# Moving the third tile's turns, residual and projection ahead of the last half of the last values

## The chip, the cores and the metric

The kernel runs on one core of one Trainium2 chip. The metric is device time in microseconds (us), the median of repeated executions. TensorE is PE in the profile (its weight loads are the row PEld), VectorE is DVE, ScalarE is ACT, GpSimd is POOL and SyncE is SP.

## What is computed

One graph attention layer over 512 targets and 512 neighbours with 128 features in 8 heads of 16, a residual and a layer norm:

```python
msg = h_neigh[None, :, :] + E[edge_types]
q = (h_target @ Wq.T + bq).reshape(Bt, H, DH)
k = (msg @ Wk.T + bk).reshape(Bt, Bn, H, DH)
v = (msg @ Wv.T + bv).reshape(Bt, Bn, H, DH)
scores = jnp.einsum('bhd,bnhd->bhn', q, k) / np.sqrt(DH).astype(np.float32)
mask = adjacency[:, None, :] == 0
attn = jax.nn.softmax(jnp.where(mask, -1000000000.0, scores), axis=-1)
attn = jnp.where(mask, 0.0, attn)
out = jnp.einsum('bhn,bnhd->bhd', attn, v).reshape(Bt, d)
x = _layernorm(x + (out @ Wo.T + bo), axis=-1)
```

The edge types are the adjacency itself, so that each neighbour that counts has edge type 1, and one message per neighbour is enough.

## The kernel before, in words

The 512 targets are four tiles of 128. A macro is one tile with four of the eight heads, so there are eight macros, 0 to 7 (LASTM is 7), and tile i is macros 2i and 2i+1. The four heads of a macro lie in four strips of 32 partitions.

Each macro goes through these steps. `units` (L521) computes raw scores by rows, and DVE takes their masked maxima (L412). `mask_scores` (L578) and `scores` (L594) compute the transposed, masked scores less that maximum; ACT takes the exponential (`exp`, L293), and POOL zeroes what is masked (L260). `values` (L614) multiplies the probabilities with the values: 4 tiles of neighbours by 4 heads, 16 instructions in the program and 32 in the trace, since each float32 matmul is two passes. A row of `values` is 128x32 weights, a quarter of the array's columns, and the four heads of one step run side by side. Its result is transposed: features by targets, with the sum of the probabilities as a 17th row of each head.

The tail of a tile has these steps, which the change and the prediction speak of:

- `copy_o(m)` copies macro m's sum out of PSUM (L297 on ACT, L451 on DVE), and raises `o_copied[m]`.
- `turn_o(part)` (L625) transposes macros back to targets by features on PE, one instruction and one pass each. `o_turned` is raised once a part.
- `normalise(part)` on DVE takes the reciprocals of the sums (L440) and multiplies (L443).
- `turn_back(part)` (L637) transposes the tile again on PE, one pass a tile; `copy_back(part)` (L302 on ACT, L456 on DVE) copies it out.
- `residual(part)` (L642) and `project(part)` (L660) add x and the output projection in PSUM, two passes each a tile.
- `moments(part)` (L463, L466), `deviation(part)` (L355, ACT), `invert_deviation(part)` (L471) and `finish(i)` (L475) are the layer norm; SP sends each part out (L229).

The parts (PARTS) are tiles 0 and 1 together, tile 2 (macros 4 and 5; the "third tile", part 1) and tile 3 (macros 6 and 7, part 2). Every engine works off its own instructions in the order in which the program lists them, written out by hand; semaphores join the engines. What sets the order around the change are the last lines of each engine's block: L725 to L738 on PE, L492 to L506 on DVE, L358 to L363 on ACT.

Of the kernel before, what the change touches and what calls it, by code (L numbers as in the profile page):

```python
# [18 lines left out]
NT = BN // P  # L19
# [22 lines left out]
LASTM = MACROS - 1  # L42
# [3 lines left out]
PARTS = [range(0, 2), range(2, 3), range(3, 4)]  # L46
# [16 lines left out]
def attention_kernel(nc, kin, qin, vin, bv, adj, adj_t, out):  # L63
    with ExitStack() as ctx:
        def sb(name, shape, dt=F32):
            return ctx.enter_context(nc.sbuf_tensor(name, shape, dt))
# [29 lines left out]
        ident32 = sb("ident32", [P, P])  # L96
# [6 lines left out]
        o_sb = sb("o_sb", [P, MACROS, P])  # L103
# [31 lines left out]
        summed = sem("summed")  # L135
        o_copied = [sem(f"o_copied{m}") for m in range(MACROS)]
        o_turned, inverted, o_ready = sem("o_turned"), sem("inverted"), sem("o_ready")
# [23 lines left out]
        def tile(i):  # L161
            return slice(P * i, P * (i + 1))
# [22 lines left out]
        turn_bank = [slot(LASTM), ps_u[0], ps_u[3]]  # L185
# [81 lines left out]
        def _(act):  # L267
# [27 lines left out]
            def copy_o(m):  # L295
                act.wait_ge(summed, m + 1)
                nc.scalar.activation(o_sb[:, m, :], sum_of(m), ACT.Identity, bias=guard[:]).then_inc(o_copied[m], 1)  # L297

            def copy_back(part):
                tiles = PARTS[part]  # L300
                act.wait_ge(back_turned, part + 1)
                nc.scalar.activation(o_back[:, tiles.start:tiles.stop, :],  # L302
                                     back_bank[part][:, 0:P * len(tiles)].rearrange("p (i b) -> p i b", b=P),
                                     ACT.Copy).then_inc(back_ready[part], 1)
# [47 lines left out]
            def deviation(part):  # L352
                tiles = slice(PARTS[part].start, PARTS[part].stop)
                act.wait_ge(aggregated, tiles.stop)
                nc.scalar.activation(std[:, tiles, :], mean_var[:, tiles, 1:2], ACT.Sqrt,  # L355
                                     bias=eps[:]).then_inc(std_ready, 1)

            copy_o(LASTM)  # L358
            deviation(0)
            copy_back(1)  # L360
            copy_back(2)
            deviation(1)
            deviation(2)  # L363

        @block.vector
        def _(dve):
# [67 lines left out]
            def normalise(part):  # L434
                tiles = PARTS[part]
                ms = slice(2 * tiles.start, 2 * tiles.stop)
                n = ms.stop - ms.start
                dve.wait_ge(o_turned, part + 1)
                turned = turn_bank[part][:, 0:P * n].rearrange("p (m g j) -> p m g j", m=n, g=QUAD)
                nc.vector.reciprocal(r_denom[:, ms, :], turned[:, :, :, DH]).then_inc(inverted, 1)  # L440
                dve.wait_ge(inverted, part + 1)
                out_ = o_norm[:, tiles.start:tiles.stop, :, :].rearrange("p i (q g) d -> p (i q) g d", q=2)
                nc.vector.tensor_tensor(out_, turned[:, :, :, 0:DH],  # L443
                                        r_denom[:, ms, :].rearrange("p m (g o) -> p m g o", o=1)
                                                         .broadcast_to(list(out_.shape)),
                                        ALU.mult).then_inc(o_ready, 1)

            def copy_o(m):
                dve.wait_ge(guard_ready, QUAD)
                dve.wait_ge(summed, m + 1)  # L450
                nc.vector.tensor_scalar(o_sb[:, m, :], sum_of(m), guard[:], None, ALU.add).then_inc(o_copied[m], 1)  # L451
# [8 lines left out]
            def moments(part):  # L460
                dve.wait_ge(projected, part + 1)
                for i in PARTS[part]:
                    nc.vector.bn_stats(stats[:, i, :], out_of(i)).then_inc(stats_ready, 1)  # L463
                for i in PARTS[part]:
                    dve.wait_ge(stats_ready, i + 1)
                    nc.vector.bn_aggr(mean_var[:, i, :], stats[:, i, :]).then_inc(aggregated, 1)  # L466

            def invert_deviation(part):
                tiles = slice(PARTS[part].start, PARTS[part].stop)
                dve.wait_ge(std_ready, part + 1)  # L470
                nc.vector.reciprocal(rstd[:, tiles, :], std[:, tiles, :]).then_inc(rstd_ready, 1)  # L471

            def finish(i):
                dve.wait_ge(rstd_ready, part_of(i) + 1)
                nc.vector.tensor_scalar(y_sb[:, i, :], out_of(i), mean_var[:, i, 0:1], rstd[:, i, :],  # L475
                                        ALU.subtract, ALU.mult).then_inc(y_ready, 1)
# [15 lines left out]
            copy_o(5)  # L492
            copy_back(0)
            copy_o(6)
            moments(0)
            normalise(1)
            normalise(2)
            invert_deviation(0)
            finish(0)
            finish(1)  # L500
            moments(1)
            moments(2)
            invert_deviation(1)
            finish(2)
            invert_deviation(2)
            finish(3)  # L506

        @block.tensor
        def _(pe):
# [87 lines left out]
                        if t == NT - 1:  # L597
                            last.then_inc(scored[g], 1)

            def values(m):  # L600
                q = m % 2
                if m < 4:
                    pe.wait_ge(unit_maxed[0], m + 4)
                elif m == 4:
                    pe.wait_ge(unit_maxed[1], MACROS)
                else:
                    exp_done(LASTM - 1, [3, 0, 1][m - 5])
                pe.wait_ge(exped, QUAD * (m + 1))
                pe.wait_ge(pool_masked, done_by(POOL_HEADS, m))
                if done_by(DVE_HEADS, m):  # L610
                    pe.wait_ge(dve_masked, done_by(DVE_HEADS, m))
                for t in range(NT):
                    for g in range(QUAD):
                        last = nc.tensor.matmul(sum_of(m)[strip(g), :], v_ones[:, t, QUAD * q + g, :],  # L614
                                                probs[:, m, g, t, :], start=(t == 0), stop=(t == NT - 1))
                last.then_inc(summed, 1)

            def turn_o(part):
                if part == 0:
                    pe.wait_ge(unit_maxed[0], MACROS)  # L620
                else:
                    exp_done(LASTM, [0, 1][part - 1])
                for n, m in enumerate(range(2 * PARTS[part].start, 2 * PARTS[part].stop)):
                    pe.wait_ge(o_copied[m], 1)
                    last = nc.tensor.transpose(turn_bank[part][:, tile(n)], o_sb[:, m, :], ident32[:])  # L625
                last.then_inc(o_turned, 1)

            def turn_back(part):
                pe.wait_ge(o_ready, part + 1)
# [14 lines left out]
            def residual(part):  # L644
                pe.wait_ge(xb_ready, 1)
                if part == 0:
                    pe.wait_ge(shifted, len(TURNED))
                elif part == 1:
                    pe.wait_ge(o_copied[6], 1)
                else:  # L650
                    exp_done(LASTM, 2)
                add_residual(PARTS[part].start)

            def project(part):
                pe.wait_ge(back_ready[part], 1)
                for i in PARTS[part]:

                    if i > PARTS[part].start:
                        add_residual(i)
                    last = nc.tensor.matmul(out_of(i), o_back[:, i, :], vin_sb[:, D:2 * D], start=False, stop=True,  # L660
                                            skip_group_check=True)
                last.then_inc(projected, 1)
# [39 lines left out]
            for t in range(NT):  # L702
                last = nc.tensor.matmul(ps_s[1][:, tile(t)], msg[:, tile(t)], vin_sb[:, 0:D], start=True, stop=True)  # L703
            last.then_inc(v_proj, 1)
            mask_scores(0)
            for p in range(2, MACROS):
                units(p, [0, 1])
                scores(p - 2, [2, 3])
                units(p, [2, 3])
                scores(p - 2, [0, 1])  # L710
                if p == 2:
                    turn_peaks(1)
                if p == 3:
                    pe.wait_ge(v_ready, 1)
                    pe.wait_ge(ones_ready, 1)
                if p == LASTM:
                    turn_o(0)
                if p >= 3:
                    values(p - 3)
                mask_scores(p - 1)  # L720
# [4 lines left out]
            values(5)  # L725
            turn_back(0)
            values(6)
            residual(0)
            project(0)
            values(LASTM)  # L730
            turn_o(1)
            turn_o(2)
            turn_back(1)
            residual(1)
            residual(2)
            turn_back(2)
            project(1)
            project(2)  # L738


# [31 lines left out]
```

## Time and profile before

| what | value |
|---|---|
| median of 3 runs | 52.37 us (52.26 to 52.46) |
| time of the profiled execution | 52.51 us |
| span of that execution in the trace | 50.7 us |
| PE busy | 44.8 us, 88% |
| DVE busy | 32.5 us, 64% |
| ACT busy | 30.6 us, 60% |
| POOL busy | 23.6 us, 46% |
| mean granted TensorE clock | 0.991 |

The span is what the trace covers; the profiled execution's own time is 1.81 us more, and lies 0.14 us above the median of the runs. A PE matmul's record overlaps with those of the next ones, since passes are pipelined, so that what a pass takes of PE's time is read from the distance between starts, not from its duration.

### The profile page before, as it was taken

Reading aid. Unit: us, or ns where it says so; the run is one execution under the profiler, and the core shown is the slowest. Engines: PE = TensorE matmul, PEld = TensorE weight load, DVE = VectorE, ACT = ScalarE, POOL = GpSimd, SP = SyncE. Lnnn points to the kernel's source line nnn. Section 1 sums busy time; section 2 is a strip of 40 time slices with the busy share of each in tenths; the row PEclk is TensorE's granted clock in tenths of the full one; section 3 lists DMA queues with packets and bytes.
Section 4 is the critical chain, followed back from the end, with each engine's and each line's share of the span. In section 5 each row is a group of like instructions: output and inputs, shape, how many; then the busy total and the mean of one; then the engine's idle time right before and its main releaser. Section 6 shows DMA issues by size and latency. Waiting matters only on the chain.

```text
span 50.7 us, 1779 instructions
## 1 busy us (share of the span) xinstructions
PE 44.8 (88%) x689; PEld 32.7 (65%) x689; DVE 32.5 (64%) x114; ACT 30.6 (60%) x62; POOL 23.6 (46%) x26
## 2 busy tenths in 40 slices
PE   0999977999999999999999999999999989989200
PEld 0328827555769488699698786997566758757000
DVE  3511629955944998969989969999301062559840
ACT  0056802826143999969959959696249899144400
POOL 4700000086018396896948919939958290000000
PEclk9999999999999999999999999999999999999996
DMA  0498997995000011110010110100000000000311
GB/s 0 88 359 229 249 315 220 362 375 208 27 13 0 0 7 1 1 1 13 0 1 1 1 20 0 1 0 13 0 0 0 13 0 0 0 0 0 103 52 52
DMA packets 6087, 3.46 MB, mean 68 GB/s; under 512 B 3136, under 2 KB 5440, under 8 KB 6080
## 3 DMA queue, kind: packets, MB, share of 16 engines
q1 hardware_dynamic: 5360, 2.64, 19.3%
q10 hardware_dynamic: 720, 0.72, 4.4%
q8 instruction: 5, 0.08, 0.7%
q14 instruction: 2, 0.02, 0.1%
HBM read 3.08 MB, written 0.26 MB: 66 GB/s over the span
## 4 chain that ended last, share of the span: by engine, by line
PE 73%; DMA 12%; DVE 4%; ACT 3%; ACTq 2%; issue 1%
PE ps_s L594 21%; PE ps_u L521 13%; DMA qin_sb<-qin 12%; PE ps_u L614 10%; PE ps_s L578 6%; PE ps_s L614 4%; PE ps_s L518 4%; ACT probs L293 2%; PE ps_s L703 2%; PE ps_u L625 2%; PE ps_s L515 2%; DVE y_sb L475 2%; PE ps_u L550 2%; PE ps_u L578 1%; PE ps_u L637 1%
## 5 line engine op out<-in xcount | busy, mean ns | idle before, releaser
L412 DVE CUSTOM_DVE_ANT_0 masked<-ps_u,mask_max 128x512 bf16<-128x512 f32 x32 | 20.5, 687 | 3.5 <-PE ps_u L521 1.4
L260 POOL TENSOR_TENSOR probs<-probs,adj_t_sb 128x512 int32<-128x512 int32 x15 | 18.8, 1274 | 6.6 <-ACT probs L293 6.6
L521 PE MATMUL ps_u<-k_sb,q_sb 32*128 32x512 f32 (+1 forms) x80 | 16.4, 534 | 0.0
L293 ACT ACTIVATE probs<-ps_s 128x512 f32<-128x512 f32 x25 | 13.2, 599 | 4.9 <-PE ps_s L594 4.6
L594 PE MATMUL ps_s<-q_sb,k_sb 32*128 32x128 f32 x160 | 9.9, 281 | 0.0
L594 PEld LDWEIGHTS ps_s<-q_sb,k_sb 32*128 32x128 f32 x160 | 8.7, 186 | 0.4 <-issue 0.4
L521 PEld LDWEIGHTS ps_u<-k_sb,q_sb 32*128 32x128 f32 x80 | 5.9, 184 | 2.9 <-issue 2.1
L244 POOL TENSOR_SCALAR mask_t<-adj_t_sb 128x512 bf16<-128x512 int32 x1 | 1.9, 1930 | 8.0 <-DMA adj_t_sb<-adj_t 8.0
L614 PE MATMUL ps_u<-probs,v_ones 128*32 128x128 f32 x160 | 5.4, 276 | 0.0
L594 PE MATMUL ps_s<-qs,k_sb 32*128 32x128 f32 x72 | 5.2, 279 | 0.0
L594 PEld LDWEIGHTS ps_s<-qs,k_sb 32*128 32x128 f32 x72 | 4.6, 186 | 0.4 <-DVE qs L424 0.4
L614 PEld LDWEIGHTS ps_u<-probs,v_ones 128*32 128x32 f32 x160 | 4.1, 109 | 0.7 <-issue 0.2
L512 PE MATMUL ps_u<-zeros 128*128 128x512 bf16 x6 | 2.7, 630 | 1.2 <-DVE zeros L367 1.2
L518 PE MATMUL ps_s<-qin_sb 128*128 128x128 f32 (+1 forms) x8 | 2.8, 443 | 0.6 <-DMA qin_sb<-qin 0.6
L578 PE MATMUL ps_s<-mask_t,ident 128*128 128x512 bf16 x10 | 3.4, 385 | 0.0
L614 PE MATMUL ps_s<-probs,v_ones 128*32 128x128 f32 x96 | 3.2, 276 | 0.0
L275 ACT ACT_TABLE_LOAD x1 | 1.3, 1283 | 3.1 <-issue 3.1
L515 PE MATMUL ps_s<-kin_sb 128*128 128x256 f32 (+1 forms) x8 | 3.0, 482 | 0.0
L451 DVE TENSOR_SCALAR o_sb<-ps_s,guard 128x128 f32<-128x128 f32 x2 | 0.7, 350 | 3.3 <-PE ps_s L614 3.3
L431 DVE SCALAR_TENSOR_TENSOR probs<-mask_t,ps_s 128x512 f32<-128x512 bf16 x4 | 2.7, 685 | 0.1
L614 PEld LDWEIGHTS ps_s<-probs,v_ones 128*32 128x32 f32 x96 | 2.4, 109 | 0.4 <-ACT probs L293 0.2
L518 PEld LDWEIGHTS ps_s<-qin_sb 128*128 128x128 f32 x8 | 1.6, 225 | 1.6 <-DMA qin_sb<-qin 1.0
(84 smaller groups left out, 54.2 us busy)
## 6 DMA issues: line engine op xcount, KB each, us to landing
adj_sb<-adj SPq DMA_DIRECT2D x4, 256.0 KB, 8.4
adj_t_sb<-adj_t SPq DMA_DIRECT2D x2, 512.0 KB, 8.8
q_sb<-peak SPq DMA_DIRECT2D x20, 0.5 KB, 2.0
qin_sb<-qin ACTq DMA_DIRECT2D x1, 256.0 KB, 6.2
kin_sb<-kin ACTq DMA_DIRECT2D x1, 194.0 KB, 2.9
qin_sb<-qin SPq DMA_DIRECT2D x1, 129.5 KB, 2.7
kin_sb<-kin SPq DMA_DIRECT2D x1, 128.0 KB, 2.9
vin_sb<-vin ACTq DMA_DIRECT2D x1, 128.0 KB, 6.7
```

The costliest lines, as they stand in the source:

```text
L244: nc.gpsimd.tensor_scalar(mask_t[:, :, tile(i)], adj_t_sb[:, :, tile(i)], 0.0, -BIG, ALU.is_equal, ALU.mult).then_inc(mask_t_ready[i], 1)
L260: nc.gpsimd.tensor_tensor(p, p, adj_t_sb[:, :, tile(m // 2)], ALU.mult).then_inc(pool_masked, 1)
L293: nc.scalar.activation(to, s, ACT.Exp, scale=SCALE).then_inc(exped, 1)
L412: nc.vector.tensor_tensor_reduce(masked[:, g, :], bank_of(m, g)[:], mask_max[:, m // 2, :], 1.0, FLOOR, ALU.add, ALU.max, to).then_inc(uni ...
L431: nc.vector.scalar_tensor_tensor(probs[:, m, g, :, :], mask_t[:, :, tile(m // 2)], BIG, s, ALU.add, ALU.min).then_inc(dve_masked, 1)
L512: nc.tensor.matmul(ps_u[0][:], zeros[:, 0:P], zeros[:], start=True, stop=True)
L515: nc.tensor.matmul(to, w_k[q], rhs, start=True, stop=True).then_inc(k_proj, 1)
L518: nc.tensor.matmul(to, w_q[q], x_t[:, cols], start=True, stop=True).then_inc(q_proj, 1)
L521: return nc.tensor.matmul(bank_of(m, g)[:, cols], q_sb[strip(g), m % 2, tile(m // 2)], k_sb[strip(g), m % 2, cols], start=True, stop=True)
L578: nc.tensor.matmul(score_bank(m, g)[:], ident[:], mask_t[:, :, tile(m // 2)], start=True, stop=False, skip_group_check=True)
L594: last = nc.tensor.matmul(score_bank(m, g)[:, tile(t)], k_sb[strip(g), q, tile(t)], shifted_q[strip(g), :], start=not by_pe(m, g), stop=Tr ...
L614: last = nc.tensor.matmul(sum_of(m)[strip(g), :], v_ones[:, t, QUAD * q + g, :], probs[:, m, g, t, :], start=(t == 0), stop=(t == NT - 1))
```

## The change

On PE, the tail's order is new. `turn_o` now takes the macros that it turns. Macros 4 and 5 are turned right behind `values(6)`, ahead of part 0's residual and projection. Macro 6 is turned ahead of `values(7)`. `values(7)` is cut in two halves (neighbour tiles 0 and 1, then 2 and 3), with `turn_back(1)` and `residual(1)` between them. `project(1)` comes right behind the second half, and macro 7 is turned behind it. On DVE, `normalise(1)` goes ahead of part 0's moments, and part 1's moments and `finish(0)` ahead of `normalise(2)`. On ACT, `copy_back(1)` and `deviation(0)` go ahead of `copy_o(7)`, and `deviation(1)` ahead of `copy_back(2)`. No arithmetic is added or removed.

```diff
@@ scalar
+            copy_back(1)
+            deviation(0)
             copy_o(LASTM)
-            deviation(0)
-            copy_back(1)
+            deviation(1)
             copy_back(2)
-            deviation(1)
             deviation(2)
@@ vector
             copy_o(6)
+            normalise(1)
             moments(0)
-            normalise(1)
+            invert_deviation(0)
+            moments(1)
+            finish(0)
             normalise(2)
-            invert_deviation(0)
-            finish(0)
             finish(1)
-            moments(1)
-            moments(2)
             invert_deviation(1)
             finish(2)
+            moments(2)
             invert_deviation(2)
             finish(3)
@@ tensor
+            def values_of(m, ts):
+                q = m % 2
+                for t in ts:
                     for g in range(QUAD):
                         last = nc.tensor.matmul(sum_of(m)[strip(g), :], v_ones[:, t, QUAD * q + g, :],
                                                 probs[:, m, g, t, :], start=(t == 0), stop=(t == NT - 1))
+                return last
...
                 if p == LASTM:
-                    turn_o(0)
+                    turn_o(0, range(4)).then_inc(o_turned, 1)
...
             values(6)
+            turn_o(1, [4, 5]).then_inc(o_turned, 1)
             residual(0)
             project(0)
-            values(LASTM)
-            turn_o(1)
-            turn_o(2)
+            turn_o(2, [6])
+            values_ready(LASTM)
+            values_of(LASTM, range(0, 2))
             turn_back(1)
             residual(1)
+            values_of(LASTM, range(2, NT)).then_inc(summed, 1)
+            project(1)
+            turn_o(2, [7]).then_inc(o_turned, 1)
             residual(2)
             turn_back(2)
-            project(1)
             project(2)
```

`values_ready(m)` holds the waits that stood at the head of `values(m)`, and the waits of `turn_o` are as before.

The first place is PE, from behind `values(6)` to the last projection, before (L642 is the residual, L660 the projection, L614 `values(7)`, L625 `turn_o`, L637 `turn_back`):

```order
L642 MATMUL ps_u<-ident,xb 128x128
L660 MATMUL ps_u<-vin_sb,o_back 128x128
L614 MATMUL ps_s<-probs,v_ones 32x128 [waits pool_masked,dve_masked,exped]
L614 MATMUL ps_s<-probs,v_ones 32x128 x15
L625 MATMUL ps_u<-ident,o_sb 128x128 [waits o_copied4,exped]
L625 MATMUL ps_u<-ident,o_sb 128x128 [waits o_copied5]
L625 MATMUL ps_u<-ident,o_sb 128x128 [waits o_copied6,exped]
L625 MATMUL ps_u<-ident,o_sb 128x128 [waits o_copied7]
L637 MATMUL ps_u<-ident,o_norm 128x128 [waits back_ready0,o_ready]
L642 MATMUL ps_s<-ident,xb 128x128 [waits o_copied6,xb_ready]
```

The same place on PE in the changed kernel (L631 is `turn_o`, L616 `values`, L644 `turn_back`, L649 the residual, L667 the projection), from the turns of macros 4 and 5 on, with part 0's projection left out between the two pieces:

```order
L616 MATMUL ps_s<-probs,v_ones 32x128 x15
L631 MATMUL ps_u<-ident,o_sb 128x128 [waits o_copied4,exped]
L631 MATMUL ps_u<-ident,o_sb 128x128 [waits o_copied5]
L649 MATMUL ps_u<-ident,xb 128x128 [waits shifted,xb_ready]
```

```order
L631 MATMUL ps_u<-ident,o_sb 128x128 [waits o_copied6,exped]
L616 MATMUL ps_s<-probs,v_ones 32x128 [waits pool_masked,dve_masked,exped]
L616 MATMUL ps_s<-probs,v_ones 32x128 x7
L644 MATMUL ps_u<-ident,o_norm 128x128 [waits back_ready0,o_ready]
L649 MATMUL ps_s<-ident,xb 128x128 [waits o_copied6,xb_ready]
L616 MATMUL ps_s<-probs,v_ones 32x128 x8
L667 MATMUL ps_s<-vin_sb,o_back 128x128 [waits back_ready1]
L631 MATMUL ps_u<-ident,o_sb 128x128 [waits o_copied7,exped]
```

Three turns, a turn back and a residual, which stood behind the last instruction of `values(7)`, now stand ahead of it, and `values(7)` is two runs of matmuls instead of one.

The second place is DVE, from the part 0 statistics to the last tile's normalising (L440 and L443), before:

```order
L466 BN_AGGR mean_var<-stats 128x2 [waits stats_ready] x2
L440 RECIPROCAL r_denom<-ps_u 128x8 [waits o_turned]
L443 TENSOR_TENSOR o_norm<-ps_u,r_denom 128x128 [waits inverted]
L440 RECIPROCAL r_denom<-ps_u 128x8 [waits o_turned]
L443 TENSOR_TENSOR o_norm<-ps_u,r_denom 128x128 [waits inverted]
```

The same place in the changed kernel:

```order
L466 BN_AGGR mean_var<-stats 128x2 [waits stats_ready] x2
L471 RECIPROCAL rstd<-std 128x2 [waits std_ready]
L463 BN_STATS stats<-ps_s 128x6 [waits projected]
L466 BN_AGGR mean_var<-stats 128x2 [waits stats_ready]
L475 TENSOR_SCALAR y_sb<-ps_u,mean_var,rstd 128x128 [waits rstd_ready]
L440 RECIPROCAL r_denom<-ps_u 128x8 [waits o_turned]
L443 TENSOR_TENSOR o_norm<-ps_u,r_denom 128x128 [waits inverted]
```

The last tile's reciprocal now stands behind the third tile's statistics, with their wait for its projection, and behind the first tile's finish.

## Rows read from the trace of the kernel before

**Rows 1.** Chain that ended last, in order of time: start us, us, what

```profile
40.94 0.41 PE ps_u L637 x2
41.35 1.01 PE ps_s L614 x32
...
43.45 1.01 PE ps_s L614 x32
44.46 0.38 PE ps_u L625 x2
```

**Rows 2.** Timeline of PE in narrow windows, `values(6)` to the turns: start us, us, instruction

```profile
42.29 0.38 PE L642 MATMUL ps_u<-ident,xb 128*128 128x128 f32 x1
...
42.50 0.28 PE L642 MATMUL ps_u<-ident,xb 128*128 128x128 f32 x1
...
43.06 0.39 PE L660 MATMUL ps_u<-vin_sb,o_back 128*128 128x128 f32 x2
43.38 0.32 PE L614 MATMUL ps_s<-probs,v_ones 128*32 128x128 f32 x4
...
44.16 0.29 PE L614 MATMUL ps_s<-probs,v_ones 128*32 128x128 f32 x4
44.39 0.33 PE L625 MATMUL ps_u<-ident,o_sb 128*128 128x128 f32 x1
```

**Rows 3.** Timeline of PE in narrow windows, the four turns of `turn_o(0)`

```profile
33.96 0.66 PE L625 MATMUL ps_u<-ident,o_sb 128*128 128x128 f32 x4
...
34.12 0.49 PE L625 MATMUL ps_u<-ident,o_sb 128*128 128x128 f32 x3
...
34.23 0.38 PE L625 MATMUL ps_u<-ident,o_sb 128*128 128x128 f32 x2
34.54 0.32 PE L614 MATMUL ps_u<-probs,v_ones 128*32 128x128 f32 x4
```

**Rows 4.** Timeline of PE in narrow windows, the last tile's turn, turn back and projection

```profile
44.95 0.33 PE L625 MATMUL ps_u<-ident,o_sb 128*128 128x128 f32 x1
...
46.07 0.27 PE L637 MATMUL ps_s<-ident,o_norm 128*128 128x128 f32 x1
...
46.71 0.49 PE L660 MATMUL ps_s<-vin_sb,o_back 128*128 128x128 f32 x2
```

**Rows 5.** Timeline, DVE, the tail; in square brackets idle time and releaser

```profile
42.50 0.35 DVE L451 TENSOR_SCALAR o_sb<-ps_s,guard 128x128 f32<-128x128 f32 x1 [0.69 <-PE ps_s L614]
...
43.48 0.50 DVE L463 BATCH_NORM_STATS2 stats<-ps_u 128x6 f32<-128x128 f32 x2 [0.63 <-PE ps_u L660]
43.90 0.30 DVE L466 BATCH_NORM_AGGREGATE mean_var<-stats 128x2 f32<-128x6 f32 x2
...
45.32 0.21 DVE L440 RECIPROCAL r_denom<-ps_u 128x8 f32<-128x8 f32 x1
...
45.56 0.29 DVE L443 TENSOR_TENSOR o_norm<-ps_u,r_denom 128x128 f32<-128x128 f32 x1
...
47.24 0.30 DVE L463 BATCH_NORM_STATS2 stats<-ps_s 128x6 f32<-128x128 f32 x1
47.57 0.18 DVE L466 BATCH_NORM_AGGREGATE mean_var<-stats 128x2 f32<-128x6 f32 x1
47.67 0.13 DVE L471 RECIPROCAL rstd<-std 128x1 f32<-128x1 f32 x1
...
47.84 0.41 DVE L475 TENSOR_SCALAR y_sb<-ps_s,mean_var,rstd 128x128 f32<-128x128 f32 x1
48.17 0.15 DVE L471 RECIPROCAL rstd<-std 128x1 f32<-128x1 f32 x1
48.35 0.41 DVE L475 TENSOR_SCALAR y_sb<-ps_s,mean_var,rstd 128x128 f32<-128x128 f32 x1
```

**Rows 6.** Timeline, ACT: the copy of macro 7's sum, then the standard deviation of tile 3

```profile
44.52 0.37 ACT L297 ACTIVATE o_sb<-ps_s,guard 128x128 f32<-128x128 f32 x1 [1.23 <-PE ps_s L614]
...
47.79 0.29 ACT L355 ACTIVATE std<-mean_var,eps 128x1 f32<-128x1 f32 x1 [0.27 <-DVE mean_var L466]
```

More of the change, by code:

```diff
@@ L598, in scores, with values_ready @@
                             last.then_inc(scored[g], 1)
-            def values(m):
-                q = m % 2
+            def values_ready(m):
                 if m < 4:
@@ L611, in values @@
                     pe.wait_ge(dve_masked, done_by(DVE_HEADS, m))
-                for t in range(NT):
+            def values_of(m, ts):
+                q = m % 2
+                for t in ts:
                     for g in range(QUAD):
@@ L615, in values, with turn_o @@
                                                 probs[:, m, g, t, :], start=(t == 0), stop=(t == NT - 1))
-                last.then_inc(summed, 1)
-            def turn_o(part):
+                return last
+            def values(m):
+                values_ready(m)
+                values_of(m, range(NT)).then_inc(summed, 1)
+            def turn_o(part, ms):
                 if part == 0:
@@ L622, in turn_o @@
                     exp_done(LASTM, [0, 1][part - 1])
-                for n, m in enumerate(range(2 * PARTS[part].start, 2 * PARTS[part].stop)):
+                for m in ms:
                     pe.wait_ge(o_copied[m], 1)
-                    last = nc.tensor.transpose(turn_bank[part][:, tile(n)], o_sb[:, m, :], ident32[:])
-                last.then_inc(o_turned, 1)
+                    last = nc.tensor.transpose(turn_bank[part][:, tile(m - 2 * PARTS[part].start)], o_sb[:, m, :],
+                                               ident32[:])
+                return last
             def turn_back(part):
```

## The prediction

> **What bounds the kernel now.** I read the chain of work that ended last first. From 40.94 us to the turns at 44.46 us it names PE alone, piece against piece [rows 1]: the turn back of part 0, the values of macro 6, part 0's residual and projection, the values of macro 7. Then it becomes a relay of single short instructions, PE, ACT and DVE in turn, up to the last finish, and the output transfer. So the tail has two stretches. In the first PE is the bound, and whatever is put ahead of the last values pass is paid in full. In the second PE is mostly waiting, and what stands there on PE is hidden. The reader should hold one instant in mind, the end of macro 7's values, 44.46 us: its last group of four starts at 44.16 and takes 0.29 to 0.30 [rows 2].
>
> Second, the timeline of PE in narrow windows, read by the distances between starts. A warm pass of 128 columns takes 0.11 us: the pass at 42.50 and the one five later, at 43.06 [rows 2]. A group of four strips of values takes 0.11 too, 43.38 to 44.16 being seven steps. A turn takes 0.16 us if it is the first of its run and 0.11 after that (33.96, 34.12, 34.23) [rows 3]. Where PE goes from a group of values to full-width work, the distance is 0.23 (44.16 to 44.39); a first residual pass is followed by its second only 0.21 later (42.29, 42.50); and from the last full-width pass, which starts at 43.17 (43.06 and 0.11), to the next values it is 0.21 [rows 2].
>
> Third, the relay behind the last values. The copy of macro 7's sum runs on ACT from 44.52 to 44.89 [rows 6], its turn on PE from 44.95 to 45.28 [rows 4], the reciprocal on DVE starts at 45.32 and the product ends at 45.85 [rows 5], the turn back starts at 46.07, the projection at 46.71 and ends at 47.20 [rows 4], the statistics start at 47.24, the last finish ends at 48.76 [rows 5]. The remaining 1.94 us of the span are the transfer and what closes it. The third tile costs this relay very little today: its turns lie in the shadow of macro 7's copy, its product is over before the reciprocal at 45.32, its projection (0.21 for two warm-started passes) is over before 46.71.
>
> **The change, part by part.** First, what comes ahead of the last values:
>
> - The turns of macros 4 and 5 take the residual's place at 42.29. The second comes 0.16 later, the residual another 0.11 later, and the residual's cold step of 0.21 becomes 0.11: 0.16 + 0.11 - 0.10 = 0.17 us.
> - The turn of macro 6 is one more step of a run: 0.11 us. Its input is there: DVE copies it from 42.50 to 42.85 [rows 5].
> - The cut in macro 7's values. Between the fourth and the fifth group there is now 0.11. There will be 0.23 to the turn back, 0.16 to the residual, 0.11 to its second pass and 0.21 to the values: 0.71, so 0.60 us more.
>
> Together 0.88 us, and macro 7's values end at 45.34. The bounds: six bare passes of 0.11 are 0.66 (two turns, a turn, a turn back, two residual passes, no price for the switches); if each inserted piece starts as cold as the pass at 42.29, about 1.10. I take 0.88, as every step in it has its own row.
>
> The switches are where a page bears on it. The rows show 0.12 lost going from strips to full width and 0.10 going back [rows 2], and the cut adds one of each. The Trainium skill, page "TensorEngine Tiling (Array Packing)", section Key Properties, says that a change of tiling mode drains TensorE, which speaks against cutting the values in two; the trace agrees that something is lost at each switch, but the turn's record starts at 44.39, 0.06 ahead of the end of the last group, so it is no whole drain here. With a whole one, each of the two new switches would cost 0.06 to 0.07 more and the sum below would be 1.20 in place of 1.07.
>
> Second, what follows the end of the values at 45.34. Undisturbed, the last tile's reciprocal starts 0.86 behind it, as now (44.46 to 45.32): at 46.20. But on DVE the third tile's statistics, and the first tile's finish, now stand ahead. The projection of part 1 starts 0.23 behind the last group's start (45.04), at 45.27. Two passes from cold take 0.49 [rows 4], to 45.76, and DVE starts 0.04 later, 45.80. From the statistics to their aggregate is 0.33 (47.24, 47.57), to the next instruction 0.10 (47.67), and a finish holds DVE for 0.33 (47.84 to 48.17) [rows 5]. So the reciprocal starts at 46.56, not 46.20: **0.36 us** of waiting. Bounds: nothing, if projection and copy run together better than I reckon; 0.50, if the statistics start 0.14 later.
>
> Third, what the relay gains. The two residual passes that today stand between the product (45.85) and the turn back are gone or done earlier. The turn back could start at 45.89 and, at 0.33 cold, end at 46.22 and not at 46.34: 0.12 us. At the end tile 2's finish no longer stands in front of the last reciprocal, which could start at 48.12 (the deviation ends at 48.08 [rows 6]) and not at 48.17: 0.05 us. Bounds: nothing, and 0.17.
>
> What I cost at nothing, with its cover. ACT's copy back and deviation of part 0 stand ahead of macro 7's copy. The turn back of part 1 starts at 43.66 + 0.33 + 0.23 = 44.22 and ends by 44.55; the two ACT instructions, each near 0.29, are over by about 45.15, and macro 7's copy is wanted at 45.40. That cover is 0.25; without it each 0.1 is paid. On DVE, normalise(1) takes the idle time between 42.85 and the statistics at 43.48 [rows 5], now 43.65. The aggregates of part 0 end at 44.20 today and about 44.37 then. Finish 1, the inversion and finish 2 come behind the last product (about 47.1) and are over before the statistics at 48.35. Macro 7's turn stands behind part 1's projection on PE, which is issued by 45.5, ahead of the end of the copy at 45.77. SP's third transfer is issued 0.5 behind its second at the least, as now.
>
> The sum: 0.88 + 0.36 - 0.12 - 0.05 = **+1.07 us**. Against the profiled execution, 52.51 us, that is 53.58. The profiled one lies 0.14 above the median of the runs, 52.37, so the forecast is **53.44 us**, 2.0% slower.
>
> **Rivals.** *DVE keeps up.* The PE part is paid, but the third tile's statistics and the finish are done when macro 7's turn arrives. 0.88 - 0.17 = +0.71: 53.08 us. For it: the two meet within 0.36, and the copy on ACT may itself be late. Against it: DVE's order puts 0.76 us of work behind a projection that cannot start before the last values are issued.
>
> *Everything is dearer.* Inserted pieces start cold (1.10), DVE waits 0.50, the relay gains nothing: +1.60, 53.97 us. For it: five of the inserted pieces carry waits of their own, and the ACT cover is thin.
>
> *The inserted work costs PE nothing, and the kernel is not slower.* The values leave three quarters of the array's columns idle in each strip, and weight loads run ahead of matmuls; if full-width pieces slipped in between the groups, the last values would end at 44.46 as before, the third tile would be out of the relay and the relay would gain 0.17: 52.20 us. It decides once the insertion costs under 0.17 with no DVE wait. Against it: all starts in rows 2 and 3 are strung in program order with no overlap, 0.11 apart at best. A gain over 0.26 would need more yet, from a shorter last transfer.
>
> **How the numbers follow.** My forecast has 0.62, DVE in time 0.15, dearer 0.17, hidden 0.06. A measurement of this kernel can tell about 0.5%, 0.26 us, from no change. Of the hidden case I put 0.04 within it and 0.02 below; all others are slower: 0.94. The range: DVE in time with bare passes is 0.66 - 0.17 = +0.49, 52.86; dearer is 53.97. I take 52.9 to 54.0, which leaves out the hidden case and the tails of these.
>
> **What the profile after would show.** Macro 7's values in two runs with 0.7 us between the start of the fourth and the fifth group; the last group starting near 45.04; ACT's copy near 45.40, released by PE and not late behind its deviation; the last tile's reciprocal near 46.56, directly behind a finish and more than 0.3 behind the end of its turn; the last finish ending near 49.8. Wrong on the first step if the last group starts before 44.8; wrong on the second if the reciprocal follows the turn by 0.04.

## The result, and the profile after

| | before | changed |
|---|---|---|
| median of 4 runs | 52.31 us (52.23 to 52.46) | 53.45 us (53.0 to 53.72) |
| ratio, 95% interval | | 1.0205 (1.013 to 1.0279) |
| profiled execution, own time and span | 52.51, 50.7 | 53.72, 51.9 |

The changed kernel is slower by 2.0%. Medians here and below are of all timed runs; ratios are of the means of the fast runs alone, those within 1.5% of their kernel's fastest. The two profiles differ in the tail, and by 0.15 us ahead of it. PE's timeline there, read in narrow windows, answers to [rows 2] and [rows 4] (L631 is now the turn, L649 the residual, L616 the values, L644 the turn back, L667 the projection):

```profile
42.43 0.33 PE L631 MATMUL ps_u<-ident,o_sb 128*128 128x128 f32 x1
...
42.71 0.28 PE L649 MATMUL ps_u<-ident,xb 128*128 128x128 f32 x1
...
43.60 0.27 PE L631 MATMUL ps_u<-ident,o_sb 128*128 128x128 f32 x1
...
44.15 0.29 PE L616 MATMUL ps_s<-probs,v_ones 128*32 128x128 f32 x4
44.38 0.33 PE L644 MATMUL ps_u<-ident,o_norm 128*128 128x128 f32 x1
...
44.54 0.28 PE L649 MATMUL ps_s<-ident,xb 128*128 128x128 f32 x1
...
44.86 0.32 PE L616 MATMUL ps_s<-probs,v_ones 128*32 128x128 f32 x4
...
45.44 0.38 PE L667 MATMUL ps_s<-vin_sb,o_back 128*128 128x128 f32 x1
...
46.09 0.30 PE L631 MATMUL ps_u<-ident,o_sb 128*128 128x128 f32 x1 [0.16 <-ACT o_sb L297]
```

The fourth group of macro 7's values starts at 44.15 and the fifth at 44.86: 0.71 us, where there was 0.11. No row of PE shows a wait between the pieces up to 45.44, so all of it is added. Behind it, the timeline of DVE and ACT answers to [rows 5] and [rows 6]:

```profile
40.99 0.35 DVE L451 TENSOR_SCALAR o_sb<-ps_s,guard 128x128 f32<-128x128 f32 x1 [2.58 <-PE ps_s L616]
...
44.92 0.29 ACT L355 ACTIVATE std<-mean_var,eps 128x2 f32<-128x2 f32 x1
...
45.57 0.37 ACT L297 ACTIVATE o_sb<-ps_s,guard 128x128 f32<-128x128 f32 x1 [0.37 <-PE ps_s L616]
45.96 0.30 DVE L463 BATCH_NORM_STATS2 stats<-ps_s 128x6 f32<-128x128 f32 x1 [0.56 <-PE ps_s L667]
...
46.29 0.18 DVE L466 BATCH_NORM_AGGREGATE mean_var<-stats 128x2 f32<-128x6 f32 x1
46.39 0.38 DVE L475 TENSOR_SCALAR y_sb<-ps_u,mean_var,rstd 128x128 f32<-128x128 f32 x1
...
46.69 0.20 DVE L440 RECIPROCAL r_denom<-ps_u 128x8 f32<-128x8 f32 x1
...
49.36 0.16 DVE L471 RECIPROCAL rstd<-std 128x1 f32<-128x1 f32 x1 [0.36 <-ACT std L355]
49.56 0.41 DVE L475 TENSOR_SCALAR y_sb<-ps_s,mean_var,rstd 128x128 f32<-128x128 f32 x1
```

Macro 7's turn ends at 46.39 (46.09 and 0.30), and its reciprocal starts at 46.69: DVE comes out of the third tile's statistics at 46.39, and then issues the first tile's finish, which holds it for 0.30. The copy on ACT, in the row at 45.57, waited for PE alone; the two ACT instructions that now stand ahead of it were over at 45.21.

The two profiles do not start the tail at the same time. The first row above, DVE's copy of macro 5's sum, is ahead of the first instruction that the change moves, and it starts 0.15 us later than in the kernel before (the load of the queries' input on the chain is 0.15 us longer, 6.35 against 6.20, see changed_again):

```profile
40.84 0.35 DVE L451 TENSOR_SCALAR o_sb<-ps_s,guard 128x128 f32<-128x128 f32 x1 [2.58 <-PE ps_s L614]
```

I therefore read the tail by a stretch of its own, from the start of that copy to the end of the last finish: 7.92 us before (48.76 - 40.84), 8.98 us changed (49.97 - 40.99), +1.06. With the 0.15 ahead of it, that is the whole 1.21 between the two profiled executions. Beside the copy itself, the stretch splits into four pieces, and the table below gives them for every kernel: up to the start of ACT's copy of macro 7's sum (PE's part); from that copy's end to the end of macro 7's turn; from there to the last reciprocal; from there to the last finish (the relay).

### The profile page after: what moved, and what is told of

It is laid out like the page before. It is cut to its first block, busy times and chain, and to the rows that moved or that the text cites. A ratio compares the mean times of both kernels' runs of the same rounds, so it can differ in the third digit from the quotient of the medians.

```text
span 51.9 us, 1780 instructions
## 1 busy us (share of the span) xinstructions
PE 44.9 (86%) x689; PEld 32.5 (63%) x689; DVE 32.5 (63%) x114; ACT 30.6 (59%) x62; POOL 23.6 (45%) x26
## 4 chain that ended last, share of the span: by engine, by line
PE 72%; DMA 12%; DVE 4%; ACT 3%; ACTq 2%; issue 1%
PE ps_s L594 20%; PE ps_u L521 13%; DMA qin_sb<-qin 12%; PE ps_u L616 10%; PE ps_s L578 5%; PE ps_s L616 4%; PE ps_s L518 4%; ACT probs L293 2%; PE ps_s L710 2%; PE ps_u L631 2%; PE ps_s L667 2%; PE ps_s L515 2%; PE ps_u L550 2%; PE ps_u L578 1%; DVE y_sb L475 1%
## 5 line engine op out<-in xcount | busy, mean ns | idle before, releaser
L616 PE MATMUL ps_u<-probs,v_ones 128*32 128x128 f32 x160 | 5.4, 276 | 0.0
L616 PEld LDWEIGHTS ps_u<-probs,v_ones 128*32 128x32 f32 x160 | 4.1, 109 | 0.7 <-issue 0.2
L616 PE MATMUL ps_s<-probs,v_ones 128*32 128x128 f32 x96 | 3.5, 277 | 0.0
L616 PEld LDWEIGHTS ps_s<-probs,v_ones 128*32 128x32 f32 x96 | 2.4, 109 | 0.6 <-issue 0.2
```

## The experiments

Each row is one profiled execution. The copy itself takes 0.37 in all of them. Medians and ratios are of the timed runs, ratios against the kernel before on the same chip. Its medians there were 52.29 beside finish0_late, stats1_late, no_cut and cut_three, 52.22 beside residual1_ahead, residual1_cut, turns_ahead and shadow, and 52.33 beside the others.

| kernel | PE's part | turn | DVE wait | relay | stretch | median | ratio, 95% interval |
|---|---|---|---|---|---|---|---|
| before | 3.68 | 0.39 | 0.04 | 3.44 | 7.92 | 52.31 | |
| changed | 4.58 | 0.45 | 0.30 | 3.28 | 8.98 | 53.45 | 1.0205 (1.013 to 1.0279) |
| changed_again | 4.59 | 0.44 | 0.31 | 3.28 | 8.99 | 53.3 | 1.0284 (1.0213 to 1.0354) |
| finish0_late | 4.59 | 0.44 | 0.04 | 3.29 | 8.73 | 53.22 | 1.0217 (1.0128 to 1.0307) |
| stats1_late | 4.58 | 0.44 | 0.04 | 3.48 | 8.91 | 53.1 | 1.0258 (1.0189 to 1.0327) |
| no_cut | 4.37 | 0.44 | 0.31 | 3.28 | 8.77 | 53.28 | 1.0281 (1.022 to 1.0341) |
| cut_three | 4.91 | 0.45 | 0.30 | 3.29 | 9.32 | 53.77 | 1.0347 (1.027 to 1.0424) |
| finish0_one_wait | 4.59 | 0.38 | 0.07 | 3.26 | 8.67 | 53.02 | 1.0235 (1.0179 to 1.0292) |
| three_undone | 4.37 | 0.38 | 0.07 | 3.27 | 8.46 | 52.85 | 1.0118 (1.0066 to 1.017) |
| residual1_ahead | 3.91 | 0.38 | 0.04 | 3.36 | 8.06 | 52.31 | 1.0054 (1.0008 to 1.01) |
| residual1_cut | 4.23 | 0.39 | 0.03 | 3.37 | 8.39 | 52.78 | 1.012 (1.0046 to 1.0193) |
| turns_ahead | 3.97 | 0.44 | 0.04 | 3.33 | 8.15 | 52.58 | 1.0103 (1.0051 to 1.0155) |
| shadow | 3.68 | 0.44 | 0.04 | 3.34 | 7.87 | 52.09 | 1.0001 (0.9953 to 1.005) |
| shadow_one_wait | 3.68 | 0.38 | 0.04 | 3.37 | 7.84 | 51.76 | 0.9986 (0.9932 to 1.0039) |

The intervals are about 0.5 to 0.9% wide to each side, 0.24 to 0.47 us, as large as most prices looked for here; the one stretch that was taken twice repeats to 0.01 us (changed, changed_again). So where a step is told by tenths, the trace tells it. The times bear out only that everything put ahead of the last values is slower; they do not order the close rows (no_cut has a higher ratio than stats1_late, and the shorter stretch). No ratio is below what its stretch gives, and some are well above it, by up to 1.2% in no_cut (1.0281, where 0.85 of 52.3 us is 1.016); its medians, 53.28 and 52.29, give 1.019. The tails do not explain that excess, and its cause stays open.

**finish0_late: is it DVE's order that holds the last reciprocal?**

```diff
             moments(1)
-            finish(0)
             normalise(2)
+            finish(0)
             finish(1)
```

> The changed kernel with one edit: on VectorE the first tile's finish stands behind the last tile's normalising and not ahead of it. Theory (two separate prices: PE insertion 0.88, DVE wait about 0.3): the last reciprocal starts 0.04 us behind the end of macro 7's turn, about 0.9 behind the end of the last values group, and the time is 0.26 us below the changed kernel's, about 53.2 (ratio to before 1.015). Rival (DVE's order is not what holds the reciprocal): it stays 0.3 behind the turn, and the time is unchanged at 53.45.

The DVE wait went from 0.30 to 0.04, and nothing else moved by more than 0.01: 8.98 to 8.73. In the timeline of DVE of finish0_late the reciprocal stands 0.13 behind the aggregate, no longer behind a finish:

```profile
45.34 0.18 DVE L466 BATCH_NORM_AGGREGATE mean_var<-stats 128x2 f32<-128x6 f32 x1
45.47 0.21 DVE L440 RECIPROCAL r_denom<-ps_u 128x8 f32<-128x8 f32 x1
```

The theory holds in the trace. The times do not show the gain: the ratio, 1.0217, lies between the two that were measured for the changed kernel, 1.0205 and 1.0284.

**stats1_late: the statistics too.**

```diff
-            moments(1)
-            finish(0)
             normalise(2)
+            moments(1)
+            finish(0)
...
-            deviation(1)
             copy_back(2)
+            deviation(1)
```

> As finish0_late, and the third tile's statistics too stand behind the last tile's normalising on VectorE; on ScalarE the last copy back goes ahead of the third tile's deviation. Theory: the finish alone held the reciprocal, the statistics are issued in time, so nothing further is gained: within 0.1 us of finish0_late, 53.2. Rival (the statistics and their wait for the projection are the hold): 0.2 us or more below finish0_late.

The reciprocal gained nothing further, as expected, but the stretch came out at 8.91 and not near 8.73. The relay behind the reciprocal rose from 3.29 to 3.48. DVE's timeline of stats1_late shows where:

```profile
47.45 0.15 DVE L471 RECIPROCAL rstd<-std 128x1 f32<-128x1 f32 x1
...
47.64 0.41 DVE L475 TENSOR_SCALAR y_sb<-ps_s,mean_var,rstd 128x128 f32<-128x128 f32 x1
47.96 0.29 DVE L463 BATCH_NORM_STATS2 stats<-ps_s 128x6 f32<-128x128 f32 x1
```

The last projection ended at 47.73, and its statistics started at 47.96 instead of 47.77, right behind tile 2's finish at 47.64. The third tile's statistics pushed its whole chain back until it met the last tile's. (The edit also swaps two instructions on ACT; DVE shows no idle time from 46.41 to 47.64, so its own order is enough for the delay.) Where the statistics stand in finish0_late, they are in nobody's way. The 0.18 misses the theory's 0.1, and not by the rival: both looked at the reciprocal alone.

**no_cut: the price of cutting the values.**

```diff
             values_ready(LASTM)
-            values_of(LASTM, range(0, 2))
             turn_back(1)
             residual(1)
-            values_of(LASTM, range(2, NT)).then_inc(summed, 1)
+            values_of(LASTM, range(0, NT)).then_inc(summed, 1)
```

> The changed kernel with macro 7's values in one run: turn back and residual of the third tile stand ahead of all of it. Theory (each cut costs two switches on PE, 0.12 and 0.10): 0.27 us below the changed kernel, about 53.2, from the turn of macro 6 to the last values group 0.27 less. Rival 1 (a switch costs nothing, only passes do): unchanged, 53.45. Rival 2 (a switch is a whole drain): 0.35 to 0.4 below.

PE's part fell by 0.21, from 4.58 to 4.37. So the switches are not free (rival 1), and they cost less than a whole drain (rival 2). The 0.06 short of the expected 0.27 is the residual's second pass, in PE's timeline of no_cut in narrow windows:

```profile
43.13 0.28 PE L644 MATMUL ps_u<-ident,o_norm 128*128 128x128 f32 x1
43.24 0.34 PE L649 MATMUL ps_s<-ident,xb 128*128 128x128 f32 x1
...
43.42 0.28 PE L649 MATMUL ps_s<-ident,xb 128*128 128x128 f32 x1
43.62 0.32 PE L616 MATMUL ps_s<-probs,v_ones 128*32 128x128 f32 x4
```

It starts 0.18 behind the first and not 0.11. The weight loads are late already ahead of it: the turn back's starts 0.17 behind that of macro 6's turn, where loads within the run are 0.11 apart:

```profile
42.91 0.14 PEld L631 LDWEIGHTS ps_u<-ident,o_sb 128*128 128x128 f32 x1
43.08 0.14 PEld L644 LDWEIGHTS ps_u<-ident,o_norm 128*128 128x128 f32 x1
```

Why is open.

**cut_three: one more cut.**

```diff
             values_of(LASTM, range(0, 2))
             turn_back(1)
+            values_of(LASTM, range(2, 3))
             residual(1)
-            values_of(LASTM, range(2, NT)).then_inc(summed, 1)
+            values_of(LASTM, range(3, NT)).then_inc(summed, 1)
```

> The changed kernel with macro 7's values cut in three: the turn back stands behind two neighbour tiles, the residual behind the third, the same passes otherwise. Theory (0.12 and 0.10 a pair of switches and a cold second residual pass): 0.27 us above the changed kernel, 53.7, all of it between the fourth and the last values group. Rival 1 (switches free): unchanged. Rival 2 (whole drain): 0.4 above.

PE's part rose by 0.33, between my 0.27 and the rival's 0.4. The narrow windows of PE of cut_three give every step:

```profile
43.34 0.29 PE L616 MATMUL ps_s<-probs,v_ones 128*32 128x128 f32 x4
43.57 0.33 PE L644 MATMUL ps_u<-ident,o_norm 128*128 128x128 f32 x1
...
43.83 0.32 PE L616 MATMUL ps_s<-probs,v_ones 128*32 128x128 f32 x4
...
43.96 0.29 PE L616 MATMUL ps_s<-probs,v_ones 128*32 128x128 f32 x4
44.18 0.38 PE L649 MATMUL ps_s<-ident,xb 128*128 128x128 f32 x1
...
44.40 0.28 PE L649 MATMUL ps_s<-ident,xb 128*128 128x128 f32 x1
44.60 0.32 PE L616 MATMUL ps_s<-probs,v_ones 128*32 128x128 f32 x4
```

From strips to full width it is 0.23 and 0.22; back, behind a warm pass, 0.20; but from a lone turn back to the values 0.26, as its own cold start (0.16 in place of 0.11) comes on top of the switch. That 0.05 I had left out, and with it the sum is 0.32. The full-width pass starts 0.06 to 0.07 before the record of the last group ends (43.63, 44.25), as in the kernel before. The ends of matmul records are modelled, so this alone does not refute a whole drain, and 0.33 lies between both theories; residual1_cut below decides it. Each switch is worth 0.09 to 0.12.

**residual1_ahead and residual1_cut: two passes and a cut, on the kernel before.**

```diff
+            residual(1)
             values(LASTM)
...
             turn_back(1)
-            residual(1)
```

> The kernel before with one edit: the third tile's residual (two passes) stands ahead of macro 7's values. Theory (PE is the bound up to the last values; the relay behind them has 0.12 us to gain once the residuals no longer stand in front of the last turn back): +0.22 - 0.12 = +0.10 us, 52.4. Rival (full-width passes slip in at no cost): -0.12, 52.2.

```diff
+            values_ready(LASTM)
+            values_of(LASTM, range(0, 2))
+            residual(1)
+            values_of(LASTM, range(2, NT)).then_inc(summed, 1)
-            values(LASTM)
...
             turn_back(1)
-            residual(1)
```

> As residual1_ahead, but the residual stands between the two halves of macro 7's values. Theory: 0.23 + 0.21 + 0.21 in place of 0.11, so +0.54 - 0.12 = +0.42 us on the kernel before, 52.75, and 0.32 above residual1_ahead. Rival 1 (switches free): like residual1_ahead. Rival 2 (whole drain): 0.45 above it.

PE's part rose by 0.23 and 0.55, for 0.22 and 0.54 expected, and the relay gave back 0.08 and 0.07, for 0.12. So the stretches came out at +0.14 and +0.47, for +0.10 and +0.42. They stand 0.33 apart, for 0.32 expected and 0.45 with a whole drain: that rival falls. The rival that full-width passes slip in free would have PE's part unchanged: it falls too.

**turns_ahead: the turns alone.** The turns of macros 4, 5 and 6 stand where the changed kernel has them, the rest as before.

```diff
             values(6)
+            turn_o(1, [4, 5]).then_inc(o_turned, 1)
             residual(0)
             project(0)
+            turn_o(2, [6])
             values(LASTM)
-            turn_o(1)
-            turn_o(2)
+            turn_o(2, [7]).then_inc(o_turned, 1)
```

> The kernel before with the turns of macros 4, 5 and 6 ahead of macro 7's values, where the changed kernel has them, and everything else as before. Theory: the last values end 0.28 us later, the relay behind them gains 0.12 since the residuals are over before the last product: +0.16 us, 52.5. Rival (the third tile's turns are what the relay pays for, and taking them out gives back more than they cost): 52.1 or less.

PE's part rose by 0.29 (0.28 expected), and the relay gave back 0.11. But the stretch came out at +0.23, not +0.16: macro 7's turn ended 0.44 behind its copy, and not 0.39. The same 0.05 to 0.06 is in the changed kernel and every other so far that turns macros 6 and 7 in two calls. In such a kernel the turn of macro 7 repeats the wait on the last exponential, which the turn of macro 6 has waited for.

**finish0_one_wait: the second wait.**

```diff
-                else:
+                elif ms[0] != LASTM:
                     exp_done(LASTM, [0, 1][part - 1])
```

> As finish0_late, and the turn of macro 7 no longer repeats the wait on the exponential that the turn of macro 6 has waited for; its only wait is the copy. Theory: two waits on one PE instruction start it 0.11 us behind the copy's end, one wait 0.06; the turn ends 0.39 instead of 0.45 behind the copy, and the stretch from macro 5's copy to the last finish falls from 8.73 to 8.67. Rival (the later turn comes from PE having gone cold, not from the second wait): 0.45 and 8.73 as before.

The turn ended 0.38 behind the copy, and the stretch was 8.67, as expected. The PE weight load of the turn shows it. In finish0_late, timeline of ACT and of PE's weight loads:

```profile
44.62 0.37 ACT L297 ACTIVATE o_sb<-ps_s,guard 128x128 f32<-128x128 f32 x1 [0.37 <-PE ps_s L616]
...
45.10 0.14 PEld L631 LDWEIGHTS ps_u<-ident,o_sb 128*128 128x128 f32 x1 [0.32 <-issue]
```

and in finish0_one_wait:

```profile
44.96 0.37 ACT L297 ACTIVATE o_sb<-ps_s,guard 128x128 f32<-128x128 f32 x1 [0.37 <-PE ps_s L616]
...
45.38 0.14 PEld L631 LDWEIGHTS ps_u<-ident,o_sb 128*128 128x128 f32 x1 [0.26 <-ACT o_sb L297]
```

The load starts 0.11 behind the copy's end (44.99) with two waits, and 0.05 (45.33) with one. The releaser reads "issue" in the first, and the copy in the second, which fits PE still working off the other wait; that reading is argued, the 0.06 for the removed wait is shown. The weight loads had paused for as long in both (0.32, and 0.26 up to the earlier start), so the rival, a cold PE, falls.

**three_undone: do the prices add up?** The edits of no_cut, finish0_late and the single wait together.

> The changed kernel with three edits together: no cut in macro 7's values, the first tile's finish behind the last tile's normalising, one wait on macro 7's turn. Theory (prices add up): 8.98 - 0.21 - 0.25 - 0.06 = 8.46 us for the stretch, still 0.54 above the kernel before, which is the price of the passes put ahead of the last values; ratio to before about 1.010. Rival (the three overlap, since the third tile's statistics take the reciprocal's place once the others are gone): 8.55 or more.

8.46, to the hundredth, with a little luck: the relay took 3.27 and not 3.29, and the DVE wait is 0.07 and not 0.04, since the third tile's aggregate now holds the reciprocal by 0.03, the rival in small. The ratio is 1.0118 (1.0066 to 1.017), for 1.010 expected. What is left above the kernel before, 0.54, is 0.69 of work on PE (3.68 to 4.37), less the 0.17 that the relay gives back, and 0.02 elsewhere.

**shadow and shadow_one_wait: keep what is free.** Nothing stands ahead of the last values; the relay alone is reordered.

```diff
             values(LASTM)
-            turn_o(1)
-            turn_o(2)
-            turn_back(1)
-            residual(1)
+            turn_o(1, [4, 5]).then_inc(o_turned, 1)
+            turn_o(2, [6])
             residual(2)
+            turn_o(2, [7]).then_inc(o_turned, 1)
+            residual(1)
+            turn_back(1)
             turn_back(2)
```

> The kernel before with nothing put ahead of the last values: behind them, the last tile's residual fills the time of ScalarE's copy of macro 7 (between the turns of 6 and 7), and the third tile's residual stands ahead of its turn back. Theory: only what is in that shadow is free; the last turn back starts 0.05 behind its product instead of 0.22, the time falls by 0.12 us, 52.2 (ratio 0.9975). Rival (the relay is set by other waits): no gain, or 0.05 lost to a later turn of macro 7.

> As shadow (nothing ahead of the last values, the last residual in the shadow of macro 7's copy), with the one wait on macro 7's turn. Theory: shadow took 7.87 us for the stretch against 7.92 before; 0.06 of its gain of 0.12 was lost to the second wait, so 7.81 now, 0.11 below before, a ratio of 0.998 that the times may not resolve. Rival (cold PE): 7.87.

PE's part is back at 3.68. In shadow the relay gains 0.10 of the expected 0.12, and the later turn of macro 7 takes back 0.05, as the rival had it: 7.87, not 7.80. With the one wait it is 7.84: 0.03 above what I expected, since the relay took 3.37 and not 3.34. In the trace this beats both kernels, by 0.08 and 1.14 us. The ratio, 0.9986 (0.9932 to 1.0039), does not tell it from the kernel before.

**changed_again: what scatters.**

> The changed kernel itself once more, beside the others on one chip. From DVE's copy of macro 5's sum to the end of the last finish it took 8.98 us, the kernel before 7.92. Expected: 8.98 within 0.03, and a ratio to before of 1.020. If the stretch holds and only the total scatters, the scatter lies ahead of the changed part.

The stretch repeats to 0.01, and the profiled execution took 52.93 us against 53.72: 0.79 less. Of that, 0.82 lies ahead of the copy of macro 5 (40.17 against 40.99). The chain in order of time names one piece, the load of the queries' input, in the changed kernel

```profile
1.63 6.35 DMA qin_sb<-qin
```

and in changed_again

```profile
1.64 5.53 DMA qin_sb<-qin
```

The 0.82 is that transfer, the same instruction in the same place, and what follows it on the chain keeps its distances. So the difference of these two profiled executions comes from the start of the kernel, not from the tail that the change rewrites. Over all fourteen profiles, macro 5's copy starts at 40.70 to 40.99 in the four where this load takes 6.05 us or more, and at 40.03 to 40.53 in the other ten; in six of them it is not on the chain at all. For the timed runs, which have no trace, it is likely and not shown. The ratio, 1.0284, misses the expected 1.020, which lies just below its interval, while the first measurement has it inside.

## Why the prediction held, and where it did not

The forecast was 53.44 us and +1.07 on the profiled execution; the median is 53.45, and the stretch grew by 1.06. The agreement of the medians to a hundredth is luck: they differ by 1.14, and the kernel before came out 0.06 below the 52.37 that the forecast was built on; the interval of the ratio spans 0.8 us. That of the stretch is less so: its pieces are below, and each missed by 0.04 or less.

**Ahead of the last values.** Forecast 0.88, measured 0.90 (3.68 to 4.58). The cut's 0.71 was met exactly. no_cut, cut_three, residual1_ahead and residual1_cut show each that PE is the bound there: passes cost their 0.11, switches 0.09 to 0.12. It is the switch and not the waits on the inserted pieces: in the changed kernel macro 6's turn, with two waits, starts at 43.60, 0.11 behind the projection pass before it. The 0.90 is 85% of the net loss of 1.06.

**The wait on DVE.** Forecast 0.36. From the end of the copy to the reciprocal it is now 0.75, where it was 0.43: measured 0.32. The mechanism was right, and finish0_late shows it. The term was 0.04 too large: the finish held DVE for 0.30 (46.39 to 46.69) and not 0.33, and the projection led to the statistics in 0.52 (45.44 to 45.96) and not 0.53. A second error did not show. I had reckoned macro 7's turn undisturbed at 0.39 behind the copy, and it ended 0.45 behind it; the wait that `turn_o(2, [7])` repeats was in the order's row, [waits o_copied7,exped], and I passed over it. While DVE holds the reciprocal this adds nothing to the sum; it only makes the wait behind the turn 0.30, where the prediction's sign was more than 0.3. Once the finish is out of the way it counts, which is why finish0_late gave back 0.25, and finish0_one_wait 0.06 more.

**The relay's gain.** Forecast 0.17, measured 0.16 (3.44 to 3.28). On the kernel before, the residual moved alone gave back only 0.08 of the 0.12 that this forecast counts for it (residual1_ahead).

**What was costed at nothing.** ACT's two instructions ahead of the copy were over at 45.21 (44.92 and 0.29), 0.36 ahead of its start, for 0.25 reckoned. From the end of the last finish to the profiled execution's own time it is 3.75 in both kernels, so the output transfer cost nothing either.

**The rivals.** That DVE keeps up: no, it waited, though finish0_late shows that moving one instruction would have made it so. That all is dearer: no, PE's part rose by 0.90 and not 1.10, the reciprocal waited 0.32 and not 0.50, and the relay did gain. That the inserted work costs PE nothing: residual1_ahead refutes it directly, 0.23 for two passes.

The drain: the Trainium skill, "TensorEngine Tiling (Array Packing)", Key Properties, says that changing the tiling mode drains TensorE. The traces agree that a switch costs something, 0.09 to 0.12 us. A wait for the whole of the last record would make the sum 1.20, further from the 1.06 than the rows' 0.12 and 0.10, and residual1_cut's 0.33 speaks against it.

## What to carry to other kernels

Work taken out of a relay of short dependent steps is only worth what it stood in the way of, here 0.16 us; put in front of the last instruction of the engine that is the bound, it cost its full issue time here, and more where it broke a run of a different tile shape. Before moving work ahead, ask what hides it now: the turns of the third tile were free in the shadow of a copy of 0.37 us. Work that stands ahead of the relay on another engine's queue should be costed with every instruction that is between it and the relay's next step, and a wait that is already satisfied, on an instruction of the relay, should be taken off.

## What the runs showed of the hardware that was not expected

- A second, long-satisfied semaphore wait on a PE instruction put its start 0.06 us later behind the wait that did end last (0.11 against 0.05). The 0.05 to 0.06 appears in all eight profiles of this tail whose turn of macro 7 has two waits, and in none of the six others. It shows where PE stands idle for the wait: macro 6's turn has two waits as well and, in a run of passes, starts 0.11 behind the pass before it.
- A single full-width pass between two runs of strips costs 0.49 us of starts (43.34 to 43.83 in cut_three) where a step within the run is 0.11.
- The landing of one input load moved the whole kernel by 0.82 us between two executions of the same program, nearly as much as the change added to PE's part (0.90).
